# Start of an attention kernel: the bias table in thirds, and the loads, stores and weight splits ahead of the first image in another order

## The chip, the cores and the metric

The kernel runs on one core of one Trainium2 chip. The metric is the device time of one execution in microseconds (us), as a median of several executions. TensorE is called PE, VectorE DVE, ScalarE ACT, GpSimd POOL and SyncE SP. "PEld" in a row is PE's weight load; "SPq" and "ACTq" are the DMA-issuing instructions in the queues of SP and ACT.

## The reference

One transformer layer over 8 images of 30 x 30 positions with 512 channels, all in float32. Attention has 8 heads of 64 and adds to each score a bias that depends only on the displacement between the two positions:

```
q, k, v = heads(x @ w_q + b_q), heads(x @ w_k + b_k), heads(x @ w_v + b_v)
bias    = (dist_bias[dist_idx] + dir_bias[dir_idx]).transpose(2, 0, 1)
attn    = softmax(q @ k^T / sqrt(64) + bias)
attn_out = layer_norm((attn @ v) @ w_o + b_o + x, ln1_g, ln1_b)
out     = layer_norm(gelu(attn_out @ w1 + b1) @ w2 + b2 + attn_out, ln2_g, ln2_b)
```

dist_idx (60 values) is the rounded-down distance and dir_idx (16 values) the direction of the displacement.

## The kernel before

The program has two stages: attention over the images one by one, which ends some 2,000 us into the span, and then the feed-forward part over all positions. The change touches only what stands ahead of the first image's loop.

**Precision.** PE multiplies float32 operands in a reduced form (fp32r). Each operand is therefore split in two, an upper part (a copy in fp32r, made by ACT) and a lower part (the value minus the upper part, by DVE or POOL), and products are taken over three pairs of parts. So every weight and every x has a cast on ACT and a subtraction on DVE before PE can use it: `upper_w`, `lower_w`, `upper_first_x`, `lower_first_x`, and for v's weights the lines 635 and 776.

**The bias.** A displacement table u of 8 heads by 63 x 59 entries is computed once: PE multiplies the 76 x 8 table of both biases with a one-hot matrix `onehot` (76 x 3717, line 988) in NCH = 9 chunks of CH = 413 columns, DVE copies each chunk from PSUM (`take_u`, line 758), and from the fourth chunk on a product waits for an earlier copy to free its PSUM. SP stores u to DRAM in two parts (lines 361, 362). `store_skew(eng, h)` (line 292) then copies head h's part of u within DRAM into `skew[h]`, 1890 rows of 30 floats, so that a tile of biases can be read as plain rows; `load_bias(h)` (line 312) reads them into one of BIAS_RING = 3 buffers with four transfers. Heads 3 to 7 are stored by SP in a loop behind load_bias(2).

**The weights of q and k.** They are used in four pairs of heads. Pair 0 (`load_raw(i, 0)`, i is 0 for q and 1 for k) and pair 1 (`load_raw(i, 1)`) come through w_qk; the split parts are stored to DRAM (`store_split`), as they are loaded again for each image. Pairs 2 and 3, the late weights `late_w`, are loaded by eight DMAs on ACT's queue (line 643), cast by ACT (line 654), subtracted by DVE (line 790) and stored by SP (line 387). `split_stored` reaches SPLITS_STORED when all eight are stored.

**Order on each engine ahead of the loop.**
- SP: tables and one-hot, raw weights and x, small vectors; wait for the ninth copy, store u; v's weights; store_split of pair 0; store_skew(0); wait for both splits; load_raw(0, 1) and (1, 1), each behind its `qk_ready`; load_bias(0); store_skew(1); packing of head 0 (`pack_upper`, line 322, and `pack_lower`, line 329, copies within SBUF); store_split of pair 1; load_bias(1); the late weights' stores; store_skew(2), load_bias(2), store_skew(3) to (7); wait for SPLITS_STORED. In the loop SP packs head 1 next.
- PE: u's nine products, the projections of q and k for pair 0 (line 846), then `values`: for t = 0 to 7 the projection of v's block t (line 860) and the first scores of head 0 (line 871) as `FIRST_V` says: none, 0, (1, 2), none, (3, 4), 5, (6, 7), none. Then `turn_max` (line 878, needs all eight maxima) and the loop: `upper_scores` (line 888), `lower_scores` (898).
- DVE: copies and subtractions, then for t = 0 to 6 `take_v(t)` (line 698, adds v's bias), at t = 1 lower_w(i, 1), the `first_max` of FIRST_V[t] (line 710), at t = 4 the late weights' subtractions. take_v(t) with t of 2 and more waits until POOL has subtracted block t - 2. Then it waits for SPLITS_STORED, and take_v(7) follows. The first first_max waits for head 0's bias.
- ACT: casts; stage (line 552) and the upper parts of q and k; eight late loads; then for t = 0 to 7 `upper_v(t)` (line 601, the cast of v's block), behind t = 0 upper_w(i, 1) (line 617), behind t = 3 the two late casts.
- POOL: the subtraction of each block of v (line 481) behind its cast.

Of the kernel before, what the change touches and what calls it, by code (L numbers as in the profile page):

```python
# [29 lines left out]
P = 128  # L30
# [43 lines left out]
def attention(nc, dram, images, x_hi, x_lo, wv, v_hi, v_lo, k_hi1, q_hi, k_padded, ident, ctx_sb):  # L74

    with ExitStack() as ctx:
# [36 lines left out]


        onehot = bias[0:DISTS + DIRS].rearrange("p r n -> p (r n)")[:, 0:NCH * CH]
        FIRST_U = 6
        u_parts = (probs[0:NH].rearrange("p r n -> p (r n)")[:, 0:FIRST_U * CH],
                   bias[0:NH].rearrange("p r n -> p (r n)")[:, NCH * CH:(2 * NCH - FIRST_U) * CH])
        table = maxima[0:DISTS + DIRS, 0:NH]
# [13 lines left out]
        late_w = [(two_pairs(p_lo, 0), two_pairs(probs, 0).bitcast(F32R)), (two_pairs(p_hi, 1), two_pairs(p_hi, 0))]  # L133

        table_landed = sem("table_landed")
        u_ready = sem("u_ready")
        u_copied = sem("u_copied")
        u_stored = sem("u_stored")
# [8 lines left out]
        wv_hi_done = sem("wv_hi_done")  # L147
        wv_lo_done = sem("wv_lo_done")
        split_stored = sem("split_stored")
        constant_step = sem("constant_step")  # L150
        SPLITS_STORED = 16 * 8
        CONSTANTS = 11
# [133 lines left out]
            stop = top - S  # L286
            return halves(bias[0:rows, h % BIAS_RING, top:(stop if stop >= 0 else None):-1])

        def store_skew(eng, h):

            rows = bass.AP(dram["u"].tensor, h * (UROWS * UCOLS) + GRID - 1, [[UCOLS, UROWS], [-1, GRID], [1, GRID]])
            eng.dma_start(dram["skew"][h].rearrange("w (r c) -> r w c", c=GRID), rows).then_inc(skew_stored, 16)

        def each_image(eng, image):

# [5 lines left out]
        with nc.Block() as block:  # L301
            @block.sync
            def _(sp):
# [43 lines left out]

                sp.dma_start(table[0:DISTS, :], dram["dist_bias"]).then_inc(table_landed, 16)
                sp.dma_start(table[DISTS:DISTS + DIRS, :], dram["dir_bias"]).then_inc(table_landed, 16)
                sp.dma_start(onehot, dram["displacement_onehot"]).then_inc(table_landed, 16)  # L350
                for counted in from_base:
                    sp.sem_inc(counted, BASE)
                load_raw(0, 0)
                load_first_x(0)
                load_raw(1, 0)
                load_first_x(1)
                sp.dma_start(b_qk[:, 0], dram["b_q"]).then_inc(small_landed, 16)
                sp.dma_start(b_qk[:, 1], dram["b_k"]).then_inc(small_landed, 16)
                sp.dma_start(bv[:, :], dram["b_v"].to_broadcast([TILE, D])).then_inc(small_landed, 16)
                sp.wait_ge(u_copied, NCH)  # L360
                sp.dma_start(dram["u"][:, 0:FIRST_U * CH], u_parts[0]).then_inc(u_stored, 16)
                sp.dma_start(dram["u"][:, FIRST_U * CH:NCH * CH], u_parts[1]).then_inc(u_stored, 16)
                with sp.Fori(0, KC) as k:
                    sp.dma_start(wv[:, 1, bass.ds(k, 1)].rearrange("p a n -> p (a n)").bitcast(F32),
                                 dram["w_v"][bass.ds(k * P, P), :]).then_inc(wv_landed, 16)
                for i in range(2):
                    store_split(i, 0)
                sp.wait_ge(u_stored, 32)
                store_skew(sp, 0)
                sp.wait_ge(split_stored, 32)  # L370
                for i in range(2):
                    sp.wait_ge(qk_ready, i + 1)
                    load_raw(i, 1)
                sp.wait_ge(skew_stored, 16)
                load_bias(0)
                store_skew(sp, 1)
                pack_upper(0, 0)
                pack_lower(0, 0)
                for i in range(2):
                    store_split(i, 1)  # L380
                sp.wait_ge(skew_stored, 32)
                load_bias(1)
                for i in range(2):
                    sp.wait_ge(late_w_lo, i + 1)
                    for part in range(2):
                        o = (2 * i + part) * KC * P
                        sp.dma_start(dram["qk_weights"][2:4, :, o:o + KC * P].rearrange("c p n -> p c n"),
                                     late_w[i][part].rearrange("p c k n -> p c (k n)").bitcast(F32)).then_inc(split_stored, 16)
                store_skew(sp, 2)
                sp.wait_ge(skew_stored, 48)  # L390
                load_bias(2)
                for h in range(BIAS_RING, NH):
                    store_skew(sp, h)
                sp.wait_ge(split_stored, SPLITS_STORED)

                def image(b, has_next):
                    for h in range(NH):

                        sp.wait_ge(scores_ready, b * STEPS + (TILES * h + BASE))
                        sp.sem_inc(head_passed, 1)  # L400
                        if h + 1 < NH:
                            pack_upper(b, h + 1)
                        if h % 2 == 0:
                            pack_lower(b, h + 1)
                        if 0 < h < NH - 2:

                            sp.wait_ge(skew_stored, 16 * NH)
                        if 0 < h < NH - 2 or has_next and h:
                            sp.wait_ge(biased, b * STEPS + TILES * h)
                            load_bias({NH - 2: 2, NH - 1: 0}.get(h, h + 2))  # L410
                        if h == 0:
                            sp.wait_ge(qk_ready, b * PROJECTIONS + 3)
                            load_weights(0, 2)
                        if h in (1, 3):
                            sp.wait_ge(qk_ready, b * PROJECTIONS + (h + 3))
                            load_weights(1, (h + 3) // 2)
                        if h == 2 or h == 4 and has_next:
                            sp.wait_ge(qk_ready, b * PROJECTIONS + (h + 3))
                            load_weights(0, h // 2 + 2)
                        if h == 4 and not has_next:  # L420

                            sp.wait_ge(qk_ready, b * PROJECTIONS + PROJECTIONS)
                            with sp.Fori(0, KC) as k:
                                sp.dma_start(x_lo[:, bass.ds(k, 1), 0:FIRST_COLS].rearrange("p a n -> p (a n)").bitcast(F32),
                                             dram["w1"][bass.ds(k * P, P), 0:FIRST_COLS]).then_inc(x_landed, 16)
                            sp.wait_ge(v_ready, b * TILES + TILES)
                            with sp.Fori(0, KC) as k:
                                sp.dma_start(wv[:, 1, bass.ds(k, 1)].rearrange("p a n -> p (a n)").bitcast(F32),
                                             dram["w_o"][bass.ds(k * P, P), :]).then_inc(wo_landed, 16)
                        if h == 4 and has_next:  # L430
                            sp.wait_ge(qk_ready, b * PROJECTIONS + PROJECTIONS)
                            load_weights(1, PAIRS)
                            with sp.Fori(0, KC) as k:
                                sp.dma_start(x_lo[:, bass.ds(k, 1)].rearrange("p a n -> p (a n)").bitcast(F32),
                                             dram["x_t"][bass.ds(k * P, P), bass.ds(b * S + S, S)]).then_inc(x_landed, 16)
                        if h % 2 and h + 1 < NH:
                            pack_lower(b, h + 1)
                        if h == NH - 1 and has_next:
                            for i in range(2):
                                sp.wait_ge(qk_ready, b * PROJECTIONS + (PROJECTIONS + i + 1))  # L440
                                load_weights(i, 1)
                            sp.wait_ge(biased, b * STEPS + STEPS)
                            load_bias(1)
                            pack_upper(b + 1, 0)
                            pack_lower(b + 1, 0)
# [98 lines left out]
            def _(act):  # L544
# [84 lines left out]
                act.wait_ge(small_landed, 48)  # L629
                nc.scalar.mul(b_qk[:, 0], b_qk[:, 0], SCALE).then_inc(small_landed, 1)  # L630
                act.wait_ge(small_landed, 49)
                stage(0, 0, 0)
                act.wait_ge(wv_landed, 16 * KC)
                for k in range(0, KC, 2):
                    nc.scalar.activation(wv[:, 0, k:k + 2], wv[:, 1, k:k + 2].bitcast(F32), ACT.Copy).then_inc(wv_hi_done, 1)
                stage(0, 1, 0)
                act.wait_ge(constant_step, CONSTANTS)
                for part in range(3):
# [7 lines left out]
                for t in range(TILES):  # L646
                    upper_v(0, t)
                    if t == 0:
                        for i in range(2):
                            upper_w(i, 1)  # L650
                    if t == 3:
                        for i in range(2):
                            act.wait_ge(late_raw_landed[i], 16 * KC)
                            nc.scalar.activation(late_w[i][0], late_w[i][1].bitcast(F32), ACT.Copy).then_inc(w_hi_done[i], 1)
                act.wait_ge(split_stored, SPLITS_STORED)

                def image(b, has_next):
# [31 lines left out]
            def _(dve):  # L689
# [89 lines left out]
                for t in range(TILES - 1):  # L779
                    take_v(0, t)  # L780
                    if t == 1:

                        for i in range(2):
                            lower_w(i, 1)
                    for i in FIRST_V[t]:
                        first_max(0, 0, i)
                    if t == 4:
                        for i in range(2):
                            dve.wait_ge(w_hi_done[i], 3)
                            nc.vector.tensor_tensor(late_w[i][1], late_w[i][1].bitcast(F32), late_w[i][0].bitcast(F32),  # L790
                                                    ALU.subtract).then_inc(late_w_lo, 1)
                dve.wait_ge(constant_step, CONSTANTS)
                dve.wait_ge(split_stored, SPLITS_STORED)

# [23 lines left out]
            def _(pe):  # L818
# [162 lines left out]
                        for at in late:  # L981
                            weigh_values(*at)

                pe.wait_ge(table_landed, 48)
                for j in range(NCH):
                    if j >= 4:
                        pe.wait_ge(u_copied, j - 3)
                    nc.tensor.matmul(u_bank(j), table, onehot[:, j * CH:(j + 1) * CH], start=True, stop=True).then_inc(u_ready, 1)
# [667 lines left out]
```

## Time and profile before

| | |
|---|---|
| median of 3 executions | 3488.16 us (3484.54 to 3488.31) |
| profiled execution | 3489.38 us |
| its span, granted PE clock | 3487.7 us, 0.986 |
| PE busy | 3300.7 us, 95% of the span |
| DVE, ACT, POOL busy | 56%, 51%, 55% |

All times of rows are from the span's start. In a timeline a row is: start, duration, engine, line, operation, output <- input, shapes, how many instructions are merged, and in brackets how long the engine was idle before and what ended that. A row of an "SPq" or "ACTq" is the issue of DMAs and not their transfer.

### The profile page before, as it was taken

Reading aid. Unit: us, or ns where it says so; the run is one execution under the profiler, and the core shown is the slowest. Engines: PE = TensorE matmul, PEld = TensorE weight load, DVE = VectorE, ACT = ScalarE, POOL = GpSimd, SP = SyncE. Lnnn points to the kernel's source line nnn. Section 1 sums busy time; section 2 is a strip of 40 time slices with the busy share of each in tenths; the row PEclk is TensorE's granted clock in tenths of the full one; section 3 lists DMA queues with packets and bytes.
Section 4 is the critical chain, followed back from the end, with each engine's and each line's share of the span. In section 5 each row is a group of like instructions: output and inputs, shape, how many; then the busy total and the mean of one; then the engine's idle time right before and its main releaser. Section 6 shows DMA issues by size and latency. Waiting matters only on the chain. (4 is left out here: it accounts for less than half of the span.)

```text
span 3487.7 us, 48717 instructions
## 1 busy us (share of the span) xinstructions
PE 3300.7 (95%) x15762; PEld 2673.5 (77%) x15762; DVE 1963.3 (56%) x3030; ACT 1763.0 (51%) x2277; POOL 1924.0 (55%) x1137
## 2 busy tenths in 40 slices
PE   6899999999999999999999689999999999999998
PEld 4677767767777777677677488888888888888886
DVE  3675775766766757857667744444444444444443
ACT  2675775775756757757757543332223333322332
POOL 2685776776766857767767634344333333433331
PEclk9999999999999999999999899999999999999999
DMA  6663453544543534535445321111111111111110
GB/s 175 114 147 77 104 131 91 139 95 97 137 98 85 145 77 104 129 93 139 97 100 132 111 67 46 41 41 42 48 36 36 36 45 41 41 45 45 36 30 16
DMA packets 127786, 288.52 MB, mean 83 GB/s; under 512 B 34070, under 2 KB 57878, under 8 KB 127510
## 3 DMA queue, kind: packets, MB, share of 16 engines
q1 hardware_dynamic: 119562, 269.33, 30.7%
q10 hardware_dynamic: 8032, 16.82, 2.1%
q8 instruction: 98, 1.61, 0.2%
q14 instruction: 94, 0.77, 0.1%
HBM read 163.33 MB, written 36.08 MB: 57 GB/s over the span
## 5 line engine op out<-in xcount | busy, mean ns | idle before, releaser
L471 POOL TENSOR_TENSOR p_lo<-probs,p_hi 120x900 fp32r<-120x900 f32 (+1 forms) x512 | 1085.5, 2133 | 456.2 <-ACT p_hi L591 406.1
L725 DVE TENSOR_TENSOR probs<-st,bias 120x900 f32<-120x900 f32 (+1 forms) x512 | 556.3, 1091 | 268.2 <-PE st L898 218.4
L710 DVE CUSTOM_DVE_ANT_0 st<-st,bias 120x900 f32<-120x900 f32 x512 | 561.8, 1105 | 231.4 <-PE st L871 221.1
L1341 ACT ACTIVATE g<-h_ps,b_col 128x384 f32<-128x384 f32 (+1 forms) x304 | 175.7, 578 | 971.2 <-PE h_ps L1531 971.2
L1424 DVE TENSOR_TENSOR h_lo<-g,h_hi 128x384 fp32r<-128x384 f32 (+1 forms) x304 | 213.0, 701 | 755.4 <-ACT h_hi L1346 751.1
L585 ACT ACTIVATE probs<-probs 120x900 f32<-120x900 f32 (+1 forms) x512 | 486.0, 949 | 178.3 <-DVE probs L725 174.5
L591 ACT ACTIVATE p_hi<-probs 120x900 fp32r<-120x900 f32 (+1 forms) x512 | 490.7, 958 | 45.1 <-ACT probs L585 3.1
L1164 POOL TENSOR_TENSOR res<-res,g_row 128x512 f32<-128x512 f32 (+1 forms) x111 | 152.5, 1402 | 474.0 <-PE z_ps L1519 460.3
L1545 PE MATMUL y_ps<-w_hi,h_hi 128*128 128x512 f32 (+1 forms) x912 | 366.6, 402 | 3.5 <-DVE h_lo L1424 2.4
L1545 PE MATMUL y_ps<-w_hi,h_lo 128*128 128x512 f32 (+1 forms) x912 | 359.7, 394 | 0.0
L1545 PE MATMUL y_ps<-w_lo,h_hi 128*128 128x512 f32 (+1 forms) x912 | 359.0, 394 | 0.0
L888 PE MATMUL st<-q_hi,k_hilo 128*120 128x450 f32 (+1 forms) x1024 | 305.7, 380 | 24.5 <-DVE v_f L698 9.8
L871 PE MATMUL st<-k_padded,q_hi 128*120 128x450 f32 x1024 | 291.9, 370 | 14.2 <-DVE maxima L710 7.0
L846 PE MATMUL st<-x_hi,w_qk 128*128 128x450 f32 x1024 | 281.6, 379 | 25.0 <-DVE probs L725 22.8
L898 PE MATMUL st<-q_lom,k_hi 72*120 72x450 f32 (+1 forms) x1024 | 295.8, 370 | 3.5 <-DVE q_lom L717 3.5
L926 PE MATMUL ct<-p_lo,v_hi 120*65 120x450 f32 x896 | 258.9, 370 | 31.2 <-POOL p_lo L471 30.3
L922 PE MATMUL ct<-p_hi,v_hi 120*65 120x450 f32 x896 | 258.0, 369 | 12.2 <-ACT ctx_sb L608 11.6
L922 PE MATMUL ct<-p_hi,v_lo 120*65 120x450 f32 x896 | 256.1, 367 | 0.0
L846 PEld LDWEIGHTS st<-x_hi,w_qk 128*128 128x128 f32 x1024 | 197.0, 195 | 56.3 <-issue 20.9
L888 PEld LDWEIGHTS st<-q_hi,k_hilo 128*120 128x120 f32 (+1 forms) x1024 | 169.6, 177 | 85.2 <-DVE maxima L710 25.0
L871 PEld LDWEIGHTS st<-k_padded,q_hi 128*120 128x120 f32 x1024 | 187.3, 184 | 55.9 <-DVE probs L725 9.9
L1531 PE MATMUL h_ps<-parts_hi,w_hi 128*128 128x384 f32 (+1 forms) x684 | 229.7, 336 | 0.0
(136 smaller groups left out, 6062.5 us busy)
## 6 DMA issues: line engine op xcount, KB each, us to landing
bias<-skew SPq DMA_DIRECT2D x256, 210.9 KB, 4.7
w_qk<-qk_weights SPq DMA_DIRECT2D x60, 512.0 KB, 5.4
q_hi<-q_hi SPq DMA_DIRECT2D x128, 225.0 KB, 3.9
x_lo<-x_t SPq DMA_DIRECT2D x32, 450.0 KB, 5.5
k_hilo<-k_padded SPq DMA_DIRECT2D x64, 225.0 KB, 2.8
k_hi<-k_padded SPq DMA_DIRECT2D x64, 225.0 KB, 4.5
k_hilo<-qk_lo SPq DMA_DIRECT2D x64, 225.0 KB, 3.7
q_lom<-qk_lo SPq DMA_DIRECT2D x64, 225.0 KB, 4.3
```

What stands on the lines that cost most here:

```text
L471: nc.gpsimd.tensor_tensor(p_lo[0:m, s % LO_RING], probs[0:m, s % FULL_RING], p_hi[0:m, s % HI_RING].bitcast(F32), ALU.subtract).then_inc(l ...
L585: nc.scalar.activation(a, a, ACT.Exp).then_inc(exped, 1)
L591: nc.scalar.activation(p_hi[0:m, s % HI_RING], a, ACT.Copy).then_inc(upper_done, 1)
L710: nc.vector.tensor_tensor_reduce(a, a, window(h, TILE, top), 1.0, -3e38, ALU.add, ALU.max, maxima[:, t:t + 1]).then_inc(maxed, 1)
L725: nc.vector.tensor_tensor(halves(probs[0:m, s % FULL_RING, :]), ring[HELD["S", s]][0:m, :, 0:HALF], window(h, m, top), ALU.add).then_inc(b ...
L846: mm = nc.tensor.matmul(staging(b, i, c)[:, n, 0:HALF], w_qk[:, i, w, k, :], xs[:, k, n * HALF:(n + 1) * HALF], start=(k == 0 and w == 0 a ...
L871: mm = nc.tensor.matmul(ring[HELD["F", TILES * h + t]][0:TILE, n, 0:HALF], q_hi[:, t * TILE:(t + 1) * TILE], k_padded[:, h % 2, n * HALF:( ...
L888: nc.tensor.matmul(ring[HELD["S", i]][0:m, n, 0:HALF], k_hilo[:, s, t * TILE:t * TILE + m], q_hi2[:, s, n * HALF:(n + 1) * HALF], start=Tr ...
L898: mm = nc.tensor.matmul(out[0:m, n, 0:HALF], k_hi1[0:DK + TILES, s, t * TILE:t * TILE + m], q_lom[:, s, n * HALF:(n + 1) * HALF], start=Fa ...
L922: nc.tensor.matmul(ct[0:DK + 1, n, 0:HALF], v[0:m, t, h], p_hi[0:m, i % HI_RING, n * HALF:(n + 1) * HALF], start=(t == 0 and v is v_hi), s ...
L926: mm = nc.tensor.matmul(ct[0:DK + 1, n, 0:HALF], v_hi[0:m, t, h], p_lo[0:m, i % LO_RING, n * HALF:(n + 1) * HALF], start=False, stop=(t == ...
L1545: mm = nc.tensor.matmul(y_ps[0:m, s, :], h_t[x][:, f % 2, s * m:(s + 1) * m], w2[w][:, f, :], start=(f + x + w == 0), stop=(f == FC - 1 an ...
```

## The change

1. The one-hot matrix is loaded by three DMAs of a third of its columns each, with a semaphore each; PE waits for a third ahead of the first, fourth and seventh product.
2. SP issues v's weights right behind x, ahead of the small vectors; ACT casts them ahead of stage(0, 0, 0).
3. SP waits for u's stores at once and issues store_skew(0) ahead of the splits of pair 0; load_bias(0) now stands between load_raw(0, 1) and load_raw(1, 1); store_skew(1) stands behind pack_upper(0, 0); load_bias(1) behind the late weights' stores.
4. The late weights are cast by ACT behind upper_w(i, 1) at t = 0 and subtracted by DVE at t = 1, ahead of the first first_max.
5. Heads 3 to 7 are skewed from ACT's queue, behind upper_v at t = 3, with a semaphore of their own.

```diff
-        FIRST_U = 6
+        FIRST_U, THIRDS = 6, 3
...
+        onehot_landed = [sem(f"onehot_landed{n}") for n in range(THIRDS)]
...
+        late_skew_stored = sem("late_skew_stored")
...
-        def store_skew(eng, h):
+        def store_skew(eng, h, stored):
...
-                sp.dma_start(onehot, dram["displacement_onehot"]).then_inc(table_landed, 16)
+                for n in range(THIRDS):
+                    cols = slice(n * CH * NCH // THIRDS, (n + 1) * CH * NCH // THIRDS)
+                    sp.dma_start(onehot[:, cols], dram["displacement_onehot"][:, cols]).then_inc(onehot_landed[n], 16)
...
                 load_first_x(1)
+                with sp.Fori(0, KC) as k:
+                    sp.dma_start(wv[:, 1, bass.ds(k, 1)].rearrange("p a n -> p (a n)").bitcast(F32),
+                                 dram["w_v"][bass.ds(k * P, P), :]).then_inc(wv_landed, 16)
...
-                with sp.Fori(0, KC) as k:
-                    sp.dma_start(wv[:, 1, bass.ds(k, 1)].rearrange("p a n -> p (a n)").bitcast(F32),
-                                 dram["w_v"][bass.ds(k * P, P), :]).then_inc(wv_landed, 16)
+                sp.wait_ge(u_stored, 32)
+                store_skew(sp, 0, skew_stored)
                 for i in range(2):
                     store_split(i, 0)
-                sp.wait_ge(u_stored, 32)
-                store_skew(sp, 0)
                 sp.wait_ge(split_stored, 32)
-                for i in range(2):
-                    sp.wait_ge(qk_ready, i + 1)
-                    load_raw(i, 1)
+                sp.wait_ge(qk_ready, 1)
+                load_raw(0, 1)
                 sp.wait_ge(skew_stored, 16)
                 load_bias(0)
-                store_skew(sp, 1)
+                sp.wait_ge(qk_ready, 2)
+                load_raw(1, 1)
                 pack_upper(0, 0)
+                store_skew(sp, 1, skew_stored)
                 pack_lower(0, 0)
                 for i in range(2):
                     store_split(i, 1)
-                sp.wait_ge(skew_stored, 32)
-                load_bias(1)
                 for i in range(2):
                     sp.wait_ge(late_w_lo, i + 1)
...
-                store_skew(sp, 2)
+                sp.wait_ge(skew_stored, 32)
+                load_bias(1)
+                store_skew(sp, 2, skew_stored)
                 sp.wait_ge(skew_stored, 48)
                 load_bias(2)
-                for h in range(BIAS_RING, NH):
-                    store_skew(sp, h)
...
-                            sp.wait_ge(skew_stored, 16 * NH)
+                            sp.wait_ge(late_skew_stored, 16 * (NH - BIAS_RING))
...
-                stage(0, 0, 0)
                 act.wait_ge(wv_landed, 16 * KC)
                 for k in range(0, KC, 2):
                     nc.scalar.activation(wv[:, 0, k:k + 2], wv[:, 1, k:k + 2].bitcast(F32), ACT.Copy).then_inc(wv_hi_done, 1)
+                stage(0, 0, 0)
...
                         for i in range(2):
                             upper_w(i, 1)
-                    if t == 3:
                         for i in range(2):
                             act.wait_ge(late_raw_landed[i], 16 * KC)
                             nc.scalar.activation(late_w[i][0], late_w[i][1].bitcast(F32), ACT.Copy).then_inc(w_hi_done[i], 1)
+                    if t == 3:
+                        for h in range(BIAS_RING, NH):
+                            store_skew(act, h, late_skew_stored)
...
                         for i in range(2):
                             lower_w(i, 1)
-                    for i in FIRST_V[t]:
-                        first_max(0, 0, i)
-                    if t == 4:
                         for i in range(2):
                             dve.wait_ge(w_hi_done[i], 3)
...
+                    for i in FIRST_V[t]:
+                        first_max(0, 0, i)
...
-                pe.wait_ge(table_landed, 48)
+                pe.wait_ge(table_landed, 32)
                 for j in range(NCH):
+                    if j * THIRDS % NCH == 0:
+                        pe.wait_ge(onehot_landed[j * THIRDS // NCH], 16)
```

## Rows read from the trace of the kernel before

**Rows 1.** The page: span, and PE's busy time.

```profile
span 3487.7 us, 48717 instructions
...
PE 3300.7 (95%) x15762; PEld 2673.5 (77%) x15762; DVE 1963.3 (56%) x3030; ACT 1763.0 (51%) x2277; POOL 1924.0 (55%) x1137
```

**Rows 2.** PE's waits, 0 to 140 us: total, times, longest.

```profile
PE st L871 <- DVE maxima L710: 7.0, 1, 7.0
PE st L888 <- DMA q_lom<-qk_lo: 5.5, 1, 5.5
PE st L888 <- DVE v_f L698: 2.9, 1, 2.9
```

**Rows 3.** Timeline of PE, DVE, ACT and POOL, 17 to 82 us.

```profile
17.51 2.92 PE L988 MATMUL ct<-bias,maxima 76*8 76x413 f32 x4 [17.51 <-DMA bias<-displacement_onehot]
...
30.11 0.57 DVE L758 COPY bias<-ct 8x413 f32<-8x413 f32 x1 [0.68 <-PE ct L988]
...
42.14 0.70 PE L860 MATMUL st<-wv,x_hi 128*120 128x512 f32 x2 [0.80 <-DVE wv L776]
...
50.10 0.64 ACT L601 ACTIVATE v_hi<-v_f 120x512 fp32r<-120x512 f32 x1 [4.83 <-issue]
...
52.15 0.63 ACT L617 ACTIVATE w_qk<-w_qk 128x512 fp32r<-128x512 f32 x1 [0.90 <-DMA w_qk<-w_k]
...
57.32 1.10 DVE L710 CUSTOM_DVE_ANT_0 st<-st,bias 120x900 f32<-120x900 f32 x1 [3.75 <-DMA bias<-skew]
...
58.54 1.10 PE L871 MATMUL st<-k_padded,q_hi 128*120 128x450 f32 x2 [6.96 <-DVE maxima L710]
...
64.99 0.63 ACT L601 ACTIVATE v_hi<-v_f 120x512 fp32r<-120x512 f32 x1 [5.29 <-DVE v_f L698]
...
65.53 1.04 ACT L654 ACTIVATE p_lo<-probs 128x1024 fp32r<-128x1024 f32 x1
...
69.71 1.22 DVE L790 TENSOR_TENSOR probs<-probs,p_lo 128x1024 fp32r<-128x1024 f32 x1
...
73.42 1.20 POOL L481 TENSOR_TENSOR v_lo<-v_f,v_hi 120x512 fp32r<-120x512 f32 x1 [3.75 <-ACT v_hi L601]
...
73.82 0.69 DVE L698 TENSOR_TENSOR v_f<-st,bv 120x512 f32<-120x512 f32 x1
...
77.29 0.37 PE L878 MATMUL st<-ident,maxima 120*8 120x120 f32 x2
...
80.58 1.10 PE L888 MATMUL st<-q_hi,k_hilo 128*120 128x450 f32 x2 [2.92 <-DVE v_f L698]
```

**Rows 4.** Timeline of SP's queue: what it issues.

```profile
41.96 3.13 SPq L333 DMA_DIRECT2D w_qk<-w_q  x4
...
49.32 1.70 SPq L312 DMA_DIRECT2D bias<-skew  x4
...
51.87 5.84 SPq L322 DMA_DIRECT2D k_hilo<-k_padded  x1
...
84.84 19.56 SPq L292 DMA_DIRECT2D skew<-u  x5
104.82 4.67 SPq L322 DMA_DIRECT2D k_hilo<-k_padded  x1
```

**Rows 5.** Stretches: busy us of each engine, granted clock, DMA share, GB/s.

```profile
65.00:83.00 18.00, 15.00 (x62) 10.69 (x61) 11.35 (x18) 5.68 (x8) 5.89 (x5) 0.93 0.85 238
81.40:88.20 6.80, 6.72 (x20) 5.71 (x20) 2.48 (x4) 2.34 (x3) 3.08 (x2) 0.56 0.59 129
92.20:97.20 5.00, 4.13 (x20) 3.45 (x19) 3.27 (x7) 2.83 (x3) 2.11 (x1) 1.00 0.62 46
117.60:122.30 4.70, 4.70 (x14) 3.52 (x15) 0.59 (x1) 4.52 (x5) 1.66 (x1) 0.58 0.70 177
```

**Rows 6.** Line 643, the loads on ACT's queue: to landing.

```profile
DMA to landing us min/median/max: 2.8/3.5/5.4
```

**Rows 7.** Line 312, the bias loads on SP's queue: to landing.

```profile
DMA to landing us min/median/max: 3.0/5.0/6.5
```

More of the change, by code:

```diff
@@ L287, in window @@
             return halves(bias[0:rows, h % BIAS_RING, top:(stop if stop >= 0 else None):-1])
-        def store_skew(eng, h):
+        def store_skew(eng, h, stored):
             rows = bass.AP(dram["u"].tensor, h * (UROWS * UCOLS) + GRID - 1, [[UCOLS, UROWS], [-1, GRID], [1, GRID]])
-            eng.dma_start(dram["skew"][h].rearrange("w (r c) -> r w c", c=GRID), rows).then_inc(skew_stored, 16)
+            eng.dma_start(dram["skew"][h].rearrange("w (r c) -> r w c", c=GRID), rows).then_inc(stored, 16)
         def each_image(eng, image):
```

## The prediction, made before the result was known

> **What bounds the kernel now.** I read the page first. The time beside the clock is one program on one core whose span is 3487.7 us [rows 1]; TensorE (PE) is busy 95% of it, so only what makes PE wait, or slows it, counts. The change touches nothing but the preparation ahead of the first image's loop, so I asked who PE waits for in the first 140 us. Beside the wait for the one-hot table at the start there are four that matter: 0.8 us for v's weights [rows 3], and 7.0 us for head 0's first maxima, 2.9 us for the last block of v and 5.5 us for the packed operands of head 1 [rows 2]. The timeline tells what stands behind each [rows 3]: the table lands at 17.51 us; DVE ends the ninth table copy at 30.68; PE sits until 58.54 because first_max of head 0 starts only at 57.32, when its bias has landed; the first scores of the loop start at 80.58, because take_v(7) stands behind the wait for all eight stored splits. Last I read SyncE's (SP's) queue, for the two things that move most: one skewed store takes under 1 us to issue, but the instruction behind it is held. The packing of k behind head 1's store takes 5.84 us to issue, the five late stores together 19.56 us, and the packing of head 1 behind them another 4.67 us [rows 4]. That last jam is PE's 5.5 us.
>
> **The table in thirds.** The first third lands early, the last where the whole table did, at about 17.5: bytes and queue are the same. PE does the first six products in its idle time. But DVE's order of work is unchanged: between the copies stand lower_w and lower_first_x, which wait for w_q and x, and those still land behind the table. DVE has only three copies less to do after 17.5, and the eighth and ninth products wait for its fourth and fifth copy. I put the ninth copy at about 29.1 instead of 30.68 and PE's two projections some 4 us earlier.
>
> **v's weights behind x.** Four loads move in front of three small ones; they land in DMA time that is free, and ScalarE (ACT) and DVE split them before the second projection ends. That saves PE's 0.8 us [rows 3]. So v starts near 37 where it started at 42.1. This is all gained ahead of the next barrier, and so is worth something only if the barrier moves too.
>
> **Head 0's skewed store first.** It goes ahead of store_split(0), and the load of q's second weights still waits for both splits, which now move behind the skewed rows: that wait ends near 42, as before. Then load_bias(0) goes ahead of k's second weights instead of behind: its first issue moves from 49.32 to about 46 [rows 4], and the bias lands some 4 to 5 us earlier, near 52.5. The price: k's raw weights follow it, and the split of them, which started at 52.15 [rows 3], starts near 54.2.
>
> **The late weights' split moves ahead.** ACT now casts the late weights right behind upper_w(1,1), and DVE subtracts them ahead of first_max(0,0,0), on which PE waits. The chain is 54.2 + 0.63 (k's cast) + 2 x 1.04 (late casts) = 56.9, then one subtraction of 1.22 [rows 3] still to do: first_max starts at about 58.1, not at 57.32. The bias that is there at 52.5 is hidden behind this. So the 7 us wait is not removed: it begins earlier and ends 0.8 us later, between 3 us earlier (if those weights land sooner) and 2 us later. In return the last splits are stored long before take_v(7) asks for them, and the two subtractions leave the later stretch.
>
> **The late skewed rows on ACT's queue.** This decides. Five stores are issued at t = 3, behind upper_v(0,3), which starts at 64.99 and now at 65.8; behind them on ACT stand upper_v(0,4) to (0,7). In the old trace ACT too goes idle while it issues: 4.83 us behind its eight loads [rows 3]. If a store holds what is behind it there as it does on SP, ACT is held for about the time of the five issues. Of the 19.56 us some 2.5 belong to the bias loads just ahead of them (median 5.0 us to landing [rows 7]), which leaves 17. Both queues have work: between 65 and 83 the DMA engines were busy for a share of 0.85, with skewed rows alone 0.62 [rows 5]. If everything SP moves there went first, ACT would be held for 0.85 x 18 + 0.62 x 17 = 25.8 us; if nothing did, 17. I take 20.5, nearer the lower end, since in the old trace the ACT queue's loads of short rows (median 3.5 us, longest 5.4) landed sooner than SP's long rows beside them (5.0, longest 6.5) [rows 6, 7]. The Trainium skill, page "DMA: Bandwidth & Descriptors", section "Queues, rings and completion order", says that an engine alternates between queues by packets and a packet holds some 9 to 17 descriptors; by it, too, short rows would not be starved, and the hold would be near 17. The same page, "Issuing engines are not separate DMA queues", says that issuing from a second engine saves only sequencer time; by it nothing of the 17 us would vanish, it would change its victim.
>
> So ACT comes free at R = 65.9 + 20.5 = 86.4. Who waits: upper_v(0,4) 0.63, the POOL subtraction 1.20, and then take_v(6), which needs it and ran at 73.82 before; from take_v(6) to PE's first scores it is 0.69 + 2 x 1.1 + 0.69, some 3.6 [rows 3]. The scores start at R + 5.5 = 91.9 instead of 80.58: 11.3 us later. PE has no other work in that time. The clock is no extra loss: the granted clock was already at its lower level (1.2 of 2.4 GHz) for the 6.8 us from 81.4 [rows 5].
>
> **What comes back.** SP is free of the late stores, so head 1's operands are packed long before they are wanted: the 5.5 us wait goes [rows 2]. After it PE ran from 117.6 to 122.3 at the lower clock [rows 5]; without the idle time that is half of 4.7, so 2.3. Together 7.8. I know no row that prices how well ACT and POOL keep up once this pause is gone; between nothing and the whole 2.3 us may be lost to it, and I take nothing.
>
> **Sum.** +11.3 - 7.8 = +3.5 us on an execution of 3489.38 us (span 3487.7 and 1.7 around it): 3492.9. That execution was 1.2 above the median of the three runs, so the forecast is 3492. A difference under 0.2%, 7 us, is about what a measurement of this kernel cannot tell from no change.
>
> **Rivals.**
> *Slower, by contention.* The two queues slow each other more than I take. Break-even is R = 82.9, and beyond R = 89.9, a hold of 24 us, the loss passes 7 us. At 25.8 it is +8.8; with the first maxima 2 us later and the clock's 2.3 not won, +13: 3501. For it: the DMA engines are at 0.85 in that stretch [rows 5]. Against: the landing times [rows 6, 7]. Chance 0.30.
> *Faster, ACT isn't held.* Its ring takes five stores at under 1 us each, as SP's took single ones. ACT is free near 70, take_v(6) isn't touched, nor does take_v(7) wait for splits: scores start at 77.29 + 0.8 + 0.7 + 0.2, about 79.0, and with so short a pause the clock stays up (3.4 of the 6.8 us from 81.4 [rows 5]). That is 1.6 + 3.4 + 7.8 = 12.8 less: about 3475. For it: nothing is on the ACT queue by then. Against: on SP what stood behind one single store was held 5.84 us [rows 4]. Chance 0.15; another 0.08 for a hold that is shorter or hidden in part, enough to win 7 us (R below 76).
> *The early gain arrives.* The weights land so early that first_max follows the bias, and all comes up to 5 us sooner, R too: -1.5 us, inside the same class as the forecast.
>
> **Numbers.** No measurable change 0.47 (R between 76 and 89.9, the forecast and the third rival), slower 0.30, faster 0.23. The forecast's own range is 3488 to 3495. As both signs hold half of the chance, the range reaches to both rivals: 3475 to 3502.
>
> **What would show it.** PE's first product near 8 us; the ninth copy near 29; v from about 37; the longest wait of PE behind the maxima, some 11 us, ended by DVE near 59; ACT idle "issue" of about 20 us from 66; POOL's v_lo of block 4 and take_v(6) near 88; PE idle before head 0's scores for some 13 us; no wait for q_lom at head 1. It would be wrong if ACT issues its stores without being held, if late weights land much earlier or later than 54, or if SP's loads of head 1's bias are delayed past head 0 by the stores on the other queue.

## The result: 19 us slower, and the profile after

The changed kernel takes 3507.52 us (median of 4 executions, 3506.03 to 3513.0) against 3488.23 us before: a ratio of 1.0061, 95% interval 1.0043 to 1.0078. The forecast was 3492, within 3475 to 3502. The profiled execution took 3506.84 us, with a span of 3505.1.

The page of the changed kernel: span and PE's busy time. PE is busy 4.9 us less than in [rows 1], and the span is 17.4 us longer, so the time is waiting.

```profile
span 3505.1 us, 48721 instructions
...
PE 3295.8 (94%) x15762; PEld 2670.6 (76%) x15762; DVE 1961.0 (56%) x3030; ACT 1762.8 (50%) x2277; POOL 1924.5 (55%) x1137
```

Who PE waits for, 0 to 160 us (total, times, longest), answering to [rows 2]. The waits for v's last block and for head 1's operands are gone; the one ahead of the first maxima has doubled (7.0 to 14.8), and a new one of 30.6 us stands at the product that turns the maxima:

```profile
PE st L882 <- DVE maxima L715: 30.6, 1, 30.6
PE st L875 <- DVE maxima L715: 14.8, 1, 14.8
```

The timeline, answering to [rows 3]. Lines are shifted: 604 is upper_v, 715 first_max, 792 the late subtractions, 703 take_v, 882 turn_max, 892 the first product of the loop's scores, 484 POOL's subtraction of v.

```profile
7.79 2.91 PE L994 MATMUL ct<-bias,maxima 76*8 76x413 f32 x4 [7.79 <-DMA bias<-displacement_onehot]
...
26.60 0.57 DVE L763 COPY bias<-ct 8x413 f32<-8x413 f32 x1
...
55.32 0.63 ACT L620 ACTIVATE w_qk<-w_qk 128x512 fp32r<-128x512 f32 x1 [7.06 <-DMA w_qk<-w_k]
...
58.07 1.22 DVE L792 TENSOR_TENSOR p_hi<-p_hi 128x1024 fp32r<-128x1024 f32 x1
...
59.21 1.10 DVE L715 CUSTOM_DVE_ANT_0 st<-st,bias 120x900 f32<-120x900 f32 x1
...
60.42 1.11 PE L875 MATMUL st<-k_padded,q_hi 128*120 128x450 f32 x2 [14.81 <-DVE maxima L715]
...
66.90 38.04 ACTq L294 DMA_DIRECT2D skew<-u  x5
...
104.99 1.15 ACT L604 ACTIVATE v_hi<-v_f 120x512 fp32r<-120x512 f32 x2 [37.46 <-issue]
...
105.69 2.32 POOL L484 TENSOR_TENSOR v_lo<-v_f,v_hi 120x512 fp32r<-120x512 f32 x2 [36.89 <-ACT v_hi L604]
...
106.98 0.69 DVE L703 TENSOR_TENSOR v_f<-st,bv 120x512 f32<-120x512 f32 x1 [32.66 <-POOL v_lo L484]
...
109.93 0.56 PE L882 MATMUL st<-ident,maxima 120*8 120x120 f32 x2 [30.64 <-DVE maxima L715]
...
110.42 1.10 PE L892 MATMUL st<-q_hi,k_hilo 128*120 128x450 f32 x2
```

PE's first product is at 7.79 us, the ninth copy ends at 27.2, ACT's cast of k's second weights starts at 55.32, the last late subtraction ends at 59.3, and only then comes first_max. All of it is near the forecast (8, 29.1, 54.2 and 58.1 for first_max). Then ACT issues the five stores for 38.04 us, and upper_v(0, 4) starts at 104.99, 37.46 us after ACT fell idle. POOL, take_v(6), two maxima, turn_max and the scores follow in 5.4 us.

What the queue of SP issued in that stretch, answering to [rows 4] (line 314 is load_bias, 294 the skewed store, 331 the last part of head 1's packing):

```profile
70.57 0.80 SPq L294 DMA_DIRECT2D skew<-u  x1
88.91 1.66 SPq L314 DMA_DIRECT2D bias<-skew  x4
...
94.95 1.18 SPq L331 DMA_DIRECT2D q_lom<-qk_lo  x1
```

Between the issue of head 2's skewed store and the load of its bias lie 17.5 us: that one store, which in the old trace let the load go 7.9 us after its issue, took twice as long here, with ACT's beside it.

What each queue moved during the hold, 66.9 to 104.94 us (q1 is SP's queue, q10 ACT's; packets, MB, share of the 16 DMA engines' time; a packet here is one row):

```profile
q1 hardware_dynamic: 3372, 4.54, 55.4%
q10 hardware_dynamic: 7193, 0.86, 33.8%
```

In engine time these shares are 21.1 us for SP and 12.9 us for ACT, together 33.9 of the 38.04 us: the engines had little time left over.

### The profile page after: what moved, and what is told of

Read it like the earlier page. It is cut to its first block and busy times, and to the rows that moved or that the text cites. A ratio compares the mean times of both kernels' runs of the same rounds, so it can differ in the third digit from the quotient of the medians.

```text
span 3505.1 us, 48721 instructions
## 1 busy us (share of the span) xinstructions
PE 3295.8 (94%) x15762; PEld 2670.6 (76%) x15762; DVE 1961.0 (56%) x3030; ACT 1762.8 (50%) x2277; POOL 1924.5 (55%) x1137
## 5 line engine op out<-in xcount | busy, mean ns | idle before, releaser
L875 PE MATMUL st<-k_padded,q_hi 128*120 128x450 f32 x1024 | 291.9, 370 | 21.7 <-DVE maxima L715 14.8
L850 PE MATMUL st<-x_hi,w_qk 128*128 128x450 f32 x1024 | 280.2, 378 | 26.7 <-DVE probs L730 22.8
L930 PE MATMUL ct<-p_lo,v_hi 120*65 120x450 f32 x896 | 258.6, 370 | 30.7 <-POOL p_lo L474 29.8
L1537 PE MATMUL h_ps<-parts_lo,w_hi 128*128 128x384 f32 (+1 forms) x684 | 229.5, 335 | 0.0
```

Of the source, the lines that this page charges most:

```text
L850: mm = nc.tensor.matmul(staging(b, i, c)[:, n, 0:HALF], w_qk[:, i, w, k, :], xs[:, k, n * HALF:(n + 1) * HALF], start=(k == 0 and w == 0 a ...
L875: mm = nc.tensor.matmul(ring[HELD["F", TILES * h + t]][0:TILE, n, 0:HALF], q_hi[:, t * TILE:(t + 1) * TILE], k_padded[:, h % 2, n * HALF:( ...
L1537: mm = nc.tensor.matmul(h_ps[:, f % 2, 0:n], w1_block(w, k, f), parts_t[e][x][:, k, 0:n], start=(k + x + w == 0), stop=(k == KC - 1 and w ...
```

## The experiments

Ratios are against the kernel before, run beside it on the same chip, with 95% intervals. All of them lie within 1% of it.

| run | median us | ratio |
|---|---|---|
| the change | 3507.5 | 1.0061 (1.0043 to 1.0078) |
| e1, late rows back on SP | 3483.6 | 0.9986 (0.9977 to 0.9996) |
| e2, late rows behind head 1's packing | 3482.4 | 0.9989 (0.9979 to 0.9999) |
| e3, SP silent during the rows | 3493.4 | 1.0018 (1.0009 to 1.0028) |
| e4, before, only the late rows on ACT | 3501.2 | 1.0044 (1.0030 to 1.0058) |
| e5, one store on ACT | 3482.7 | 0.9979 (0.9969 to 0.9990) |
| e8, before with parts 1 and 2 | 3482.4 | 0.9974 (0.9965 to 0.9983) |
| f1, late rows behind load_weights too | 3476.0 | 0.9957 (0.9940 to 0.9973) |
| f2, and late weights behind the maxima | 3472.6 | 0.9949 (0.9932 to 0.9965) |
| f3, and head 0's bias first | 3468.5 | 0.9944 (0.9927 to 0.9960) |
| f3 again | 3472.0 | 0.9955 (0.9939 to 0.9970) |
| f4, all weight splits behind the maxima | 3472.9 | 0.9949 (0.9935 to 0.9964) |

**e1: part 5 undone.**

```diff
                 load_bias(2)
+                for h in range(BIAS_RING, NH):
+                    store_skew(sp, h, late_skew_stored)
...
-                    if t == 3:
-                        for h in range(BIAS_RING, NH):
-                            store_skew(act, h, late_skew_stored)
```

> The changed kernel with one part undone: heads 3 to 7 are skewed from SP's queue again, behind load_bias(2). Theory A (ScalarE is held by its five issues, 38 us, and that is the whole loss): no issue idle of over 1 us on ScalarE after 66 us, turn_max at about 79.3 us, the head 0 scores at about 80, the wait for head 1's operands back at 2 to 5 us, total about 3485 us (3481 to 3490). Theory B (the loss comes from the late weights' split ahead of the first maxima): still about 3500 us or more. Theory C (both): between 3490 and 3500.

Its PE, in the timeline:

```profile
79.45 0.37 PE L881 MATMUL st<-ident,maxima 120*8 120x120 f32 x2
...
80.40 0.67 PE L891 MATMUL st<-q_hi,k_hilo 128*120 128x450 f32 x2 [0.58 <-DVE v_f L702]
...
114.35 1.10 PE L891 MATMUL st<-q_hi,k_hilo 128*120 128x450 f32 x2 [4.93 <-DMA q_lom<-qk_lo]
```

Theory A holds: turn_max at 79.45, scores at 80.40, and head 1's operands are waited for again, 4.93 us. Taking this one part back is worth 3507.5 - 3483.6 = 24 us; the rest of the change is no loss, but a gain of 0.14% (interval 0.04 to 0.23%).

**e4: part 5 alone, in the kernel before.** The same five stores, behind ACT's late casts at t = 3, and not on SP.

> The kernel before with a single part of the change: heads 3 to 7 are skewed from ScalarE's queue behind its late casts at t = 3. Theory A1: ScalarE is held some 35 to 40 us from 67 us on, the wait for head 1's operands is gone, total 3505 to 3512 us, all of the change's loss. Theory A2: the same. Theory B (loss from the late weights): 3485 to 3490 us. Theory D (the hold exists only because the new order gives SP more to move at the same time): hold 17 to 25 us, total 3490 to 3496.

```profile
64.48 1.40 ACTq L293 DMA_DIRECT2D skew<-u  x1
...
65.92 8.32 ACTq L293 DMA_DIRECT2D skew<-u  x1
...
74.27 24.34 ACTq L293 DMA_DIRECT2D skew<-u  x3
...
98.65 1.15 ACT L600 ACTIVATE v_hi<-v_f 120x512 fp32r<-120x512 f32 x2 [31.65 <-issue]
...
103.59 0.56 PE L879 MATMUL st<-ident,maxima 120*8 120x120 f32 x2 [26.75 <-DVE maxima L711]
```

The first store costs 1.40 us, the second 8.32, three more 24.34; upper_v follows at 98.65, and turn_max waits 26.7 us. The five issues take 34.1 us, just under A1's 35 to 40 and well over D's 17 to 25. The total, 3501.2, lies under the lowest value that theory A1 gave (3505) and 5 us over D's highest (3496): a loss comes with this part in either order of the rest. Its size differs: 13 us between the medians when the part is put into the kernel before, 24 when it is taken out of the changed one. In the traces turn_max moves by 26.3 us here (from 77.29 [rows 3]) and by 30.5 there; why the medians differ by more is open.

**e5: one store on ACT.** Head 3's rows stay on ACT's queue, heads 4 to 7 are on SP's behind load_bias(2).

> As e1, but head 3's rows alone stay on ScalarE's queue at t = 3; heads 4 to 7 are on SP's behind load_bias(2). If what is held is the instruction behind a second store, a single one costs ScalarE its issue alone, 0.8 to 1.5 us: turn_max at 79 to 80 us, total as e1, 3480 to 3486. If any store on that queue holds it until its own rows are made, over 5 us of idle at 67 us and 3487 or more.

```profile
65.08 1.38 ACTq L294 DMA_DIRECT2D skew<-u  x1
...
77.38 0.37 PE L883 MATMUL st<-ident,maxima 120*8 120x120 f32 x2
```

One store costs 1.38 us of issue and holds no cast. In e4 the first store's issue took 1.40 us and the second's 8.32: what is held is the next DMA issue on the queue, and ACT's casts wait because they stand behind it. The total does not differ from e1's measurably.

**e3: the hold without SP's transfers.**

```diff
                 sp.wait_ge(skew_stored, 32)
+                sp.wait_ge(late_skew_stored, 16 * (NH - BIAS_RING))
                 load_bias(1)
```

> As the changed kernel, but SP issues nothing from its load of head 1's bias on until the five stores on ScalarE's queue have landed. It measures the hold without SP's transfers. Theory A1 (the two queues' transfers are served one after another, so the hold is the sum of all that both issue): hold 38.04 falls to about 20 us, the 17 of the stores alone and some 3 to 4 of late weights still moving; the head 0 scores at about 93 us. Theory A2 (the stores on this queue are slow by themselves, as five of 1890 short rows): hold stays over 33 us. Total under A1 about 3497 us, since head 1's bias then lands late; under A2 3510 us or more.

```profile
65.54 20.12 ACTq L294 DMA_DIRECT2D skew<-u  x5
...
85.71 1.15 ACT L605 ACTIVATE v_hi<-v_f 120x512 fp32r<-120x512 f32 x2 [19.54 <-issue]
...
90.66 0.56 PE L883 MATMUL st<-ident,maxima 120*8 120x120 f32 x2 [12.74 <-DVE maxima L716]
```

The hold falls from 38.04 to 20.12 us, so 18 us of it hang on SP's transfers. The engine time says the same: SP's queue has a share of 20.4% of these 20.12 us (4.1 us, late weights still moving), and 21.1 us in the changed kernel, 17.0 more. Without the 4.1 the stores alone come to about 16, near the 17 of the prediction. PE's scores start at 91.15, for 93 forecast, and the total of 3493.4 is some 4 us under the forecast one.

How the two queues share shows in the packets of each. First this run, 72 to 86 us, ACT's stores alone; then the changed kernel, 77 to 87 us, ACT's stores beside SP's one for head 2; then the changed kernel beside SP's loads and copies, most of them of long rows, for the whole stretch from 91 to 104.94 us and for its slowest part, 96 to 99 us:

```profile
q10 hardware_dynamic: 5536, 0.66, 69.2%
```

```profile
q10 hardware_dynamic: 2233, 0.27, 46.6%
q1 hardware_dynamic: 1697, 0.20, 33.4%
```

```profile
q1 hardware_dynamic: 655, 2.21, 71.8%
q10 hardware_dynamic: 2120, 0.25, 24.5%
```

```profile
q1 hardware_dynamic: 187, 0.62, 97.6%
q10 hardware_dynamic: 38, 0.00, 1.6%
```

Alone, 5536 short rows go in 14 us, 395 in one; with a store on both queues 2233 + 1697 = 3930 go in 10 us, 393 in one. Over such a stretch a second queue adds nothing; the two share one rate, and ACT's part of it is 223 rows a us, though the engines' busy share is only 0.69 and 0.80. In pieces of 2 us the rate swings, from 277 to 436 for the one queue and from 215 to 618 for both, so the two means agree more closely than either is known, and what sets the rate no run shows. Beside SP's long rows ACT's stores go at 152 a us, and for 3 us of that nearly stand still, with 38 rows.

**e2: late rows behind head 1's packing.** SP's part of image 0 stands ahead of its loop, so that these stores are issued once.

```diff
                         if h % 2 == 0:
                             pack_lower(b, h + 1)
+                        if late_rows and h == 0:
+                            for late in range(BIAS_RING, NH):
+                                store_skew(sp, late, late_skew_stored)
```

> As the changed kernel, but heads 3 to 7 are skewed from SP's queue behind the packing of head 1 (SP's part of the first image stands outside the loop for it). Theory A: ScalarE not held, head 0's scores at about 80 us, no wait for head 1's operands, no fall of the clock in between: 12 us under the kernel before, about 3476 us (3472 to 3481). Theory B: about 3495 us or more.

```profile
117.90 1.12 PE L853 MATMUL st<-x_hi,w_qk 128*128 128x450 f32 x2 [5.89 <-DMA w_qk<-qk_weights]
```

```profile
87.42 19.59 SPq L294 DMA_DIRECT2D skew<-u  x5
107.05 4.68 SPq L308 DMA_DIRECT2D w_qk<-qk_weights  x1
```

Head 1's operands came in time, but PE now waited 5.89 us for pair 2's weights, whose load is next on SP behind the stores (issued for 4.68 us). The forecast of 3476 was missed by 6 us: the jam had only passed to the next load on the queue.

**f1: behind that load as well.** The same loop over `late` stands behind load_weights(0, 2).

> As e2, but the five late stores stand on SP's queue behind the first load_weights(0, 2) of the loop as well, the load that PE waited 5.9 us for in e2. If the stores' jam is what PE waited for: no wait of over 1 us on PE between 80 and 140 us, no low clock there (2.5 us), total 8 us under e2's profile at the end of the first image, some 3476 us (3473 to 3480). If another transfer takes the place again, head 2's packing or head 3's bias, a wait of 3 to 8 us between 110 and 170 us and about 3482.

No wait over 1 us on PE between 80 and 140 us, and 3476.0 us, 6.4 under e2 with intervals that do not meet. Up to 175 us PE waits for no transfer longer than 1 us, so no other one takes the place.

**f2: the late weights behind the first maxima.**

```diff
-                        for i in range(2):
-                            lower_w(i, 1)
+                        lower_w(0, 1)
+                    for i in FIRST_V[t]:
+                        first_max(0, 0, i)
+                    if t == 1:
+                        lower_w(1, 1)
                         for i in range(2):
                             dve.wait_ge(w_hi_done[i], 3)
...
-                    for i in FIRST_V[t]:
-                        first_max(0, 0, i)
```

> As f1, but k's second split and the late weights' subtractions stand behind head 0's first first_max on DVE, and their casts behind upper_v(0, 1) on ScalarE. It prices moving the late weights ahead of the first maxima. If that step was what kept PE's wait there (a chain to about 58 us): PE goes on at about 54 instead of 60.4, as soon as head 0's bias has landed, total 4 to 7 us under f1. If the bias lands only at 58 or later, no difference.

```profile
52.55 1.10 DVE L718 CUSTOM_DVE_ANT_0 st<-st,bias 120x900 f32<-120x900 f32 x1 [4.04 <-DMA bias<-skew]
...
53.77 1.10 PE L879 MATMUL st<-k_padded,q_hi 128*120 128x450 f32 x2 [7.07 <-DVE maxima L718]
...
73.11 0.37 PE L886 MATMUL st<-ident,maxima 120*8 120x120 f32 x2
```

first_max now starts at 52.55, with the bias, and PE goes on at 53.77 instead of 60.32 in f1; turn_max comes 6.5 us earlier (73.11 and 79.61). Of this 3.4 us show between the medians, and the intervals overlap: the trace shows the gain, the times alone do not settle it.

**f3: head 0's bias first.**

```diff
+                sp.wait_ge(skew_stored, 16)
+                load_bias(0)
                 sp.wait_ge(split_stored, 32)
                 sp.wait_ge(qk_ready, 1)
                 load_raw(0, 1)
-                sp.wait_ge(skew_stored, 16)
-                load_bias(0)
```

> As f2, but load_bias(0) is issued as soon as head 0's rows are stored, ahead of both second loads of raw weights. The bias should land near 46 us, and PE have no wait before the first maxima; turn_max at 63 to 66 us. Then take_v(7) waits for the late weights' stores instead, which end near 75 us: head 0's scores at 74 to 77. Total within 2 us of f2 if that wait takes over; 6 us or more under f2 if the stores too come early.

```profile
50.04 0.63 ACT L625 ACTIVATE w_qk<-w_qk 128x512 fp32r<-128x512 f32 x1 [3.80 <-DMA w_qk<-w_q]
...
51.38 1.10 DVE L718 CUSTOM_DVE_ANT_0 st<-st,bias 120x900 f32<-120x900 f32 x1
...
52.59 1.10 PE L879 MATMUL st<-k_padded,q_hi 128*120 128x450 f32 x2 [6.21 <-DVE maxima L718]
...
71.01 0.37 PE L886 MATMUL st<-ident,maxima 120*8 120x120 f32 x2
```

load_bias(0) is issued from 38.57 on, but first_max starts only at 51.38: q's second split, ahead of it on DVE, now has the late raw weights. turn_max comes 2.1 us before f2's; PE still waits, 6.2 us, and the wait for the late weights' stores did not come. Repeated:

> f3 once more in more rounds, for its interval: 20 us under the kernel before, ratio 0.9944 (0.993 to 0.9955).

3472.0 us, ratio 0.9955. f3 beats both kernels, the one before by 18 to 20 us; against f2 its medians (3468.5 and 3472.0 against 3472.6) say nothing.

**f4: all weight splits behind the first maxima.**

> As f3, but q's second split too and all weight splits stand behind first_max 1 and 2 on DVE, and their casts behind upper_v(0, 1) on ScalarE. In f3 DVE stood 7.3 us at q's second split with head 0's bias landed. If that split is what PE's last wait hangs on: PE goes on near 47 us instead of 52.6. Then either turn_max comes 3 to 5 us earlier and the total falls to about 3464, or the wait moves to the late weights' stores ahead of take_v(7), which end near 70 us: a wait of 2 to 5 us before head 0's scores and a total within 2 us of f3.

```profile
48.63 0.67 PE L876 MATMUL st<-k_padded,q_hi 128*120 128x450 f32 x2 [1.91 <-DVE maxima L717]
...
67.05 0.37 PE L883 MATMUL st<-ident,maxima 120*8 120x120 f32 x2
...
71.52 0.68 DVE L705 TENSOR_TENSOR v_f<-st,bv 60x512 f32<-60x512 f32 x1 [5.13 <-DMA qk_weights<-p_hi]
...
72.25 1.10 PE L893 MATMUL st<-q_hi,k_hilo 128*120 128x450 f32 x2 [4.84 <-DVE v_f L705]
```

PE goes on at 48.63 and turns the maxima at 67.05, 4 us before f3, and then waits 4.84 us for the last stored splits: the scores start at 72.25, f3's at 71.95, and the total, 3472.9, can't be told from f3's. The next floor is the chain of the late weights' stores.

**e8: parts 1 and 2 alone, in the kernel before.**

> The kernel before with parts 1 and 2 of the change alone: the one-hot table in thirds, v's weights behind x. PE's wait for v's weights (0.8 us) is gone and v starts 5 to 6 us earlier. If the next barrier, the first maxima, hangs on the split stores alone: bias lands no earlier, total within 1 us of the kernel before. If u's earlier copies let the splits be stored earlier, SP's chain and the first maxima come 3 us earlier: about 3485.

```profile
27.83 1.61 SPq L346 DMA_DIRECT2D qk_weights<-w_qk  x2
...
34.51 3.12 SPq L334 DMA_DIRECT2D w_qk<-w_q  x4
```

```profile
50.31 1.10 DVE L713 CUSTOM_DVE_ANT_0 st<-st,bias 120x900 f32<-120x900 f32 x1 [0.68 <-DMA bias<-skew]
...
51.53 1.10 PE L874 MATMUL st<-k_padded,q_hi 128*120 128x450 f32 x2 [6.12 <-DVE maxima L713]
...
113.41 1.10 PE L891 MATMUL st<-q_hi,k_hilo 128*120 128x450 f32 x2 [8.83 <-DMA q_lom<-qk_lo]
```

The second case, and more of it: in the old order the splits are issued at 27.83, ahead of head 0's skewed store, the wait for them ends at 34.5 instead of 41.96 [rows 4], and the first maxima start at 50.31 instead of 57.32 [rows 3]. Total 3482.4, 8 us (0.26%) under the kernel before where 3 were forecast, though head 1's operands are waited for 8.83 us. By the medians these two parts alone are worth no less than parts 1 to 4 together (e1: 0.14%), but the intervals overlap. In the changed kernel the same load of q's second weights is issued at 41.21 us, 6.7 later, with the splits behind the skewed rows; no run has part 3 alone.

## Why the prediction was wrong

- **What bounds it, and where.** Right: all is decided ahead of head 1. The copy of head 0's context from PSUM comes 22.7 us later than before: 154.37 us, and 131.67 in the kernel before. From there to the end the span's distance shrinks to 17.4 us, in two executions whose short stretches of low clock lie elsewhere; no run was made on that.
- **The thirds, v's weights.** Right in direction, with the ninth copy at 27.2 us, 1.9 earlier than forecast; PE's wait for v's weights is gone and v starts at about 36 (37 forecast).
- **Head 0's skewed store first.** Right: load_raw(0, 1) is issued at 41.21 (near 42 forecast) and load_bias(0) at 44.54 (46); f2, where first_max waits for nothing else, has the bias at 52.55 (52.5).
- **First maxima.** The chain was right and 1.1 us short: 59.21 for 58.1, as k's weights came at 55.32 and not 54.2. The wait on PE ahead of it was 14.8 us, not some 11. f2 shows its cause: with k's second split and the late weights' subtractions behind it, first_max starts with the bias.
- **The hold on ACT: the term that failed.** 20.5 us were taken, with 25.8 as the worst case; it was 38.04. The 17 for the stores alone were near (20.12 in e3, 4.1 of it late weights). The 3.5 for contention were 18. Three things were wrong in it. The worst case took SP's traffic from the old trace's 65 to 83 us, 0.85 x 18 = 15.3 us, which has head 2's store in it; but SP had no late stores to issue, and head 2's bias and the whole packing of head 1 (from 88.91 on) fell into the hold as well, so that SP's part was 21.1 us. It also let the engines be busy whenever both queues have work: 0.80 was measured from 77 to 87 us, and 4.1 us of the hold belong to neither queue. And the landing times of [rows 6, 7], taken as a sign that the ACT queue suffers little, are those of loads and said nothing of stores whose rate is the limit: a store on the other queue cut ACT's rate from 395 rows a us to 223, and long rows on SP's to 152.
- **From R to the scores.** R + 5.5 was forecast; 104.99 to 110.42 is 5.4. R itself came 18.5 us late: 17.5 from the hold, 1.0 from its start at 66.90. The scores came 110.42 - 80.58 = 29.8 us late.
- **What comes back.** 7.8 forecast; 29.8 - 22.7 = 7.1 at head 0's context. The wait for head 1's operands is gone, and from 131 to 160 us the granted clock was 1.00. The 0.7 that is missing is all that can have been lost to ACT and POOL keeping up; it is a remainder and was not measured by itself.
- **The sum** with the measured hold in place of 20.5 is 3.5 + 17.5 + 1.1 = +22.1, against 22.7 at head 0's context. The rival of contention was the right one, but its price ended at +13.
- **The Trainium skill**, page "DMA: Bandwidth & Descriptors", section "Queues, rings and completion order", has each engine alternate between queues by packets of some 9 to 17 descriptors. The prediction drew from it that short rows are not starved and that the hold would be near 17. By number the first holds, apart from a few us: from 91 us on 2120 of ACT's rows went beside 655 of SP's, though 38 beside 187 from 96 to 99 us. The second did not follow. From the shares of that stretch a row of SP's took some 0.24 us of an engine and one of ACT's 0.026 (an estimate: share x 13.94 us x 16 engines / rows), so ACT got three rows of four and a quarter of the engines' time. The same page's section "Issuing engines are not separate DMA queues" says that a second issuing engine saves only sequencer time; 393 rows a us from two queues against 395 from one agree, and the time was not even saved, but taken from an engine that had work.

A general error stands behind the term: the contention was bounded by what the old order moved in the same stretch. The better bound, as far as this case shows, is all that the other queue can issue until the hold ends, once nothing stops it, taken in full: e3's 20.1 us and the 17.0 us of engine time that SP's queue had more in the changed kernel make 37.1, for 38.04 measured.

## What to carry to other kernels

A DMA of many short rows is cheap to issue once and dear to issue twice in a row: what stands behind the second on that queue waits for the first, so such stores belong behind everything that is wanted soon, on an engine with no computing to do, and in e2 even one needed load behind them cost what the move had won. When a queue is relieved of such work, ask what it will issue in the freed time, and add that to the price of the work on its new queue.

## What the runs showed of the hardware

- Two queues of short rows (120 bytes, DRAM to DRAM) do not add up: 393 rows a us from both over 10 us, 395 from one over 14 us, at busy shares of 0.80 and 0.69.
- With SP's transfers beside them, issues on ACT cost 1.4 us for the first such store, 8.3 for the second, 24.3 for three more (e4), and with SP silent 20.1 for all five (e3); ACT's casts behind them are held as long. A single one holds none (e5).
- Beside SP's long rows ACT's short ones went at 152 a us, 0.24 of the engines' time for three rows of four.
